# LayerNorm statistics of the first expert stage computed beside the state-space stage's output products

**Profiler page.** How to read it: one execution, slowest core, us unless ns; L and a number is a source line. 1 busy time by engine, 2 the same in 40 slices (tenths; PEclk the granted TensorE clock), 3 DMA queues, 4 the chain that set the end, 5 groups by cost and what they waited for, 6 DMA issues and landing times. The chain is left out here.

```text
span 2539.6 us, 34042 instructions
## 1 busy us (share of the span) xinstructions
PE 2335.5 (92%) x12534; PEld 1769.2 (70%) x12534; DVE 1399.0 (55%) x2483; ACT 1106.1 (44%) x1883; POOL 1120.3 (44%) x660
## 2 busy tenths in 40 slices
PE   6988999976999977999998989999999999949997
PEld 3368999963767755998896667777776777725554
DVE  4667888864222224555655865466456555453332
ACT  3466777711111113433533554646456454522211
POOL 0448999901232322442454445454545535203442
PEclk8899999987999998999999999999999999979999
DMA  3494362228221222000001100000000001054222
GB/s 113 193 372 151 105 270 84 92 96 267 65 35 30 35 38 80 1 1 1 1 1 36 40 1 19 24 1 19 1 23 1 20 9 34 1 190 134 43 43 64
DMA packets 109811, 173.53 MB, mean 68 GB/s; under 512 B 30770, under 2 KB 77874, under 8 KB 107572
## 3 DMA queue, kind: packets, MB, share of 16 engines
q1 hardware_dynamic: 94676, 150.59, 16.8%
q0 software_dynamic: 14976, 20.78, 4.8%
HBM read 122.24 MB, written 51.27 MB: 68 GB/s over the span
## 5 line engine op out<-in xcount | busy, mean ns | idle before, releaser
L668 POOL TENSOR_TENSOR mb_dbx<-mb_ud,mb_bb 128x1024 f32<-128x1024 f32 x128 | 301.8, 2363 | 81.0 <-DMA mb_dz<-mb_dbx 35.8
L528 DVE TENSOR_TENSOR_SCAN mb_h<-ps,mb_dbx 128x1024 f32<-128x1024 f32 x128 | 292.2, 2288 | 63.0 <-ACT ps L633 44.6
L2367 PE MATMUL ps<-a_eT,a_v 128*128 128x512 f32 x576 | 296.4, 596 | 4.8 <-ACT a_eT L2244 4.8
L2200 POOL TENSOR_TENSOR a_e<-a_e,a_rc 128x1024 f32<-128x1024 f32 (+5 forms) x144 | 189.1, 1320 | 247.9 <-DVE a_rc L2116 247.5
L1008 POOL DMA_INDIRECT e_acc<-e_hid,e_ids x78 | 123.7, 1586 | 371.0 <-DVE e_hid L1309 363.3
L2126 DVE TENSOR_REDUCE a_mx<-ps 128x1 f32<-128x1024 f32 (+7 forms) x256 | 192.6, 752 | 158.2 <-PE ps L2346 157.1
L2244 ACT ACTIVATE a_eT<-ps 128x512 f32<-128x512 f32 x288 | 171.2, 595 | 243.6 <-PE ps L2357 242.7
L809 PE MATMUL ps<-mb_dg,mb_hts 128*128 128x128 f32 x2048 | 251.1, 276 | 0.4
L809 PEld LDWEIGHTS ps<-mb_dg,mb_hts 128*128 128x128 f32 x2048 | 239.9, 193 | 1.9 <-issue 1.9
L1295 DVE COPY e_work<-ps 128x256 f32<-128x256 f32 x78 | 33.2, 425 | 357.3 <-PE ps L1126 357.3
L1872 POOL TENSOR_TENSOR a_elo<-a_e,a_ehi 128x1024 fp32r<-128x1024 f32 x48 | 117.8, 2453 | 221.3 <-ACT a_ehi L1725 115.8
(11 more groups left out here) (392 smaller groups left out, 5269.2 us busy)
## 6 DMA issues: line engine op xcount, KB each, us to landing
mb_bb<-mb_db_rows SPq DMA_DIRECT2D x16, 1024.0 KB, 12.9
mb_dg<-mb_ddiag SPq DMA_DIRECT2D x15, 1024.0 KB, 13.0
e_wg<-in_g SPq DMA_DIRECT2D x8, 688.0 KB, 9.9
e_wu<-in_u SPq DMA_DIRECT2D x8, 688.0 KB, 10.5
e_wd<-in_d SPq DMA_DIRECT2D x8, 640.0 KB, 10.5
mb_ddiag<-mb_dbx SPq DMA_DIRECT2D x8, 512.0 KB, 3.5
mb_xz<-mb_dxa SPq DMA_DIRECT2D x8, 512.0 KB, 3.5
mb_xz<-mb_dz SPq DMA_DIRECT2D x8, 512.0 KB, 4.4
```

What stands on the lines that cost most here:

```text
L528: dve.tensor_tensor_scan(h[:, at % 2, :], pair(at % 2), dbx[:, at % 2, :], 0.0, ALU.mult, ALU.add).then_inc(s_h, 1)
L668: pool.tensor_tensor(dbx[:, at % 2, :], ud[:, kk % 2, 0, :], bb[:, n, :], ALU.mult).then_inc(s_dbx, 1)
L2200: pool.tensor_tensor(probs(i, h), probs(i, h), rc[:, q:q + 1].to_broadcast([P, (i + 1) * P]), ALU.mult).then_inc(s["en"], 1)
L2367: mm = pe.matmul(ps[:, 6 + rows[u, i] % 2, :], v[:, j, u % 2, :], eT[:, k % ER, :], start=(j == 0), stop=(j == i))
```

**Timings so far.**

| what | value |
|---|---|
| time, median of 3 runs | 2543.26 us (2538.41 to 2549.05) |
| profiled execution: its own time, its span | 2541.39 us, 2539.6 us |
| busy share of the span: TensorE, VectorE, ScalarE, GpSimd | 92%, 55%, 44%, 44% |
| 524 to 553 us (output products): TensorE, VectorE, ScalarE busy of 29.00 us | 27.75, 13.76, 0.20 us |
| 553 to 567 us (start of the expert stage): TensorE, VectorE, ScalarE busy of 14.00 us | 5.31, 13.30, 3.47 us |
| 645 to 760 us (expert tiles): TensorE busy of 115.00 us | 115.00 us |
| landing of the expert stage's constants (issued at 552.79) and router weights (issued at 553.18) | 2.3 us, 2.5 us |

**Reference program.**

```python
h = _layernorm(x, axis=-1) * (1 + ca) + sa
x = x + ga * _L0_attn_ref(h, ...)          # state-space block (in_proj, conv, scan, out_proj)
h = _layernorm(x, axis=-1) * (1 + cb) + sb  # the LayerNorm of this case
x = x + gb * _L0_ffn_ref(h, ...)           # 8 experts, the best 2 for each token

def _layernorm(x, axis=-1, eps=1e-05):
    m = jnp.mean(x, axis=axis, keepdims=True)
    v = jnp.var(x, axis=axis, keepdims=True)
    return (x - m) / jnp.sqrt(v + eps)
```

**Change tried.** In `mamba`, VectorE now issues the `bn_stats` of tile j - 1 after it has added tile j, for tiles 0 to 13. After tile 8's addition it also makes mean and variance of the first batch element's eight tiles (`spread(0)`), and after tile 11's the reciprocal (`inverse(0)`). ScalarE takes the square root for these eight tiles at the end of its part of `mamba`. In `moe` of layer 0, VectorE begins with the scaling of tiles 0 to 7 at once. Ahead of tile 8 it makes the statistics of tiles 14 and 15, then mean, variance and reciprocal of the second batch element's eight tiles; ScalarE's first instruction there is now the square root of that half alone.

```diff
             dve.wait_ge(s_tp, 2 * NIT)
+            norm = Norm(dve, own, g, x)
             for j in range(NT):
                 dve.wait_ge(s_op, j + 1)
                 if j >= 2:
                     dve.wait_ge(s_res, j - 1)
                 own(dve.tensor_tensor(tmp[:, j % 2, :], ps[:, j % 8, 0:D], mod[:, j // TB, GA * D:(GA + 1) * D], ALU.mult))
                 dve.tensor_tensor(x[:, j, :], x[:, j, :], tmp[:, j % 2, :], ALU.add).then_inc(s_res, 1)
+                if j > 0:
+                    dve.wait_ge(s_res, j)
+                    if j < NT - 1:
+                        norm.stats(x, j - 1, 1)
+                if j == TB:
+                    norm.spread(0, False)
+                if j == TB + 3:
+                    norm.inverse(0, 1)
@@ mamba, scalar
                 if at + 2 < NIT:
                     decay(at + 2)
+            act_root(act, g, 0, 1)
@@ mamba, end
+    g.norms += 1
@@ moe, scalar
-            if hs is None:
-                act_sqrt(act, nrm, g, 1)
-            else:
-                act_root(act, g, 1, 1)
+            act_root(act, g, 1, 1)
@@ moe, vector
             if hs is None:
-                dve_rstd(dve, own, x, nrm, g, 1, False)
+                norm = Norm(dve, own, g, x)
                 for j in range(NT):
+                    if j == TB:
+                        norm.stats(x, NT - 2, 2)
+                        norm.spread(1, False)
+                        norm.inverse(1, 1)
                     ins = dve.tensor_scalar(xn[:, j, 0:D], x[:, j, :], mean[:, j:j + 1], rstd[:, j:j + 1], ALU.subtract, ALU.mult)
                     if j % 4 == 3:
                         ins.then_inc(s_nrm, 1)
```

**Forecast.** VectorE was taken to set the pace between the stages, with TensorE idle; its shortened chain and the router's earlier chain come out level, together saving 5.8 us (0.23%), giving 2537.4 us, range 2531 to 2544 us.

**After the run.** About level: a run takes 0.24% less time than it did.

| | before | after |
|---|---|---|
| median | 2543.04 us (2538.41 to 2549.05, 11 runs) | 2537.68 us (2535.14 to 2539.65, 11 runs) |
| ratio, 95% interval | | 0.9976 [0.9969, 0.9983] |
| profiled execution: its time, its span | 2541.39, 2539.6 us | 2536.3, 2534.5 us |

The kernel is faster by 0.24%: 2543.04 x 0.0024 = 6.1 us, with 4.3 to 7.9 us by the interval. The medians differ by 5.4 us and the two profiled spans by 5.1 us.

What follows compares the result with a forecast made beforehand.

Steps and rivals of the forecast that it cites:

- The expert tiles keep TensorE busy, so an earlier start reaches the end.: Expert tiles: TensorE is fully busy there, so an earlier start should reach the kernel's end whole.
- One statistic of 0.33 us fits into the 0.84 us that VectorE waits before each output tile, and the small steps are worked off by tile 14.: Output products: a 0.33 us statistic fits VectorE's 0.84 us idle; small steps of 1.5 and 1.1 us clear by tile 14.
- So the stage of the output products ends when it did.: Output products: the added VectorE work fits into its slack, so the stage's end does not move.
- VectorE's chain gets 4 us shorter, the router's chain starts 6 us earlier, both end level, and the sum is 5.8 us.: Expert stage's head: last scaling about 4 us earlier, router's chain 6 us earlier, logits' copy near 572.15; gain 5.8 us, 0.23%.
- The other way that was feared: Output products to gather: late output tiles or row traffic against expert weights; gather gains nothing, stage before ends 3 us later, 2546 us.

**Why the prediction was right, and which steps of it missed.**

- **The main cause.** The kernel became 0.24% faster (0.9976 [0.9969, 0.9983]) because VectorE's chain at the head of the first expert stage lost the statistics of 14 tiles. From that stage's first VectorE instruction to the copy of the router's logits took 25.16 us and takes 18.44 us, 6.72 us less. With only the statistics moved beside the output products, and the rest of the LayerNorm left whole, it took 20.47 us and the kernel was 0.9982 [0.9973, 0.9990] of the time before: 4.69 of the 6.72 us. With only the split into halves it took 25.86 us, and no gain can be told (0.9995 [0.9985, 1.0004]).
- **"The expert tiles keep TensorE busy, so an earlier start reaches the end."** It held, within the noise. In the two profiles the copy of the logits, the first gather and the first expert product all come 5.29 us earlier, and the span is 5.1 us shorter. That last agreement is partly luck: from the first gather to the end took between 1940.0 and 1944.7 us in six profiles of six kernels that are the same there. The measured times carry the step better. Heads shorter by 6.72, 4.69, 1.63 and -0.70 us (the whole change, the statistics alone, TensorE kept busy, the split alone) went with gains of 6.1, 4.6, 1.8 and 1.3 us by the ratios, and each head lies inside the interval of its gain.
- **"One statistic of 0.33 us fits into the 0.84 us that VectorE waits before each output tile, and the small steps are worked off by tile 14."** It held from the third tile on (before the first two VectorE waited 2.92 and 1.76 us): the wait falls to 0.51 us, is gone behind tiles 8 and 11, and is 0.51 us again at the last tile.
- **"So the stage of the output products ends when it did."** This missed in the profile: the expert stage started at 554.26 instead of 552.83 us, 1.43 us later. VectorE's added work is not the cause: the second output tile was already 1.43 us late (528.87 against 527.44) before the first statistic ran at 529.67, and the last tile was 1.42 us late (553.04 against 551.62). 0.15 us of it came from the stages before; the rest is VectorE's first two waits for TensorE, together 5.97 instead of 4.68 us, with a granted clock of 0.50 instead of 0.64 in the stretch from 522 to 526 us, after the same 2.85 us of idle time. From the start of the gate product that opens the output stage to the end of its last addition it took 31.85, 31.84 and 30.15 us in three profiles of kernels without the added statistics (before, the split alone, TensorE kept busy), and 33.13, 31.84 and 30.15 us in three of kernels with them (the whole change, the statistics alone with TensorE kept busy, the statistics alone). Those first two waits were 4.68, 4.68, 2.99, 5.97, 4.68 and 2.99 us, which accounts for the differences. So the added work does not make the stage longer; the clock's return spreads it by up to 3 us. The Trainium skill, "TensorE: Matmul & The Clock Gate", Part 1, says that the monitor behind the clock runs freely and does not start with the kernel, so that the same kernel is at the low rate for different times in different runs; these six lengths, of three values after the same idle time, agree.
- **"VectorE's chain gets 4 us shorter, the router's chain starts 6 us earlier, both end level, and the sum is 5.8 us."** The mechanism held; the size was 0.9 us too small. VectorE needed 9.38 us from the stage's start to its first pass (the passes are four products of 128x2048 that prepare rows for the experts), where about 10.1 us had been summed: to 562.4 for the last scaling, less 552.83, and 0.5 us, not named, for the casts ahead of the passes. The listed terms themselves add up to 562.1, so 0.3 us of the miss is a slip of the sum; the copy of the modulation hides behind the scalings (0.16 us), and the small steps with the root take 2.72 us instead of 2.9. The router's chain, from ScalarE's first eviction to the logits turned back, was taken over at its length of before, 13.39 us (577.96 - 564.57), and took 12.62 us (571.88 - 559.26). The two did not end level: VectorE comes last by 0.9 us.
- **What the prediction did not have: TensorE's clock.** Before, TensorE was idle 8.69 us ahead of the transposes of the scaled tiles, and the clock granted from 562.5 to 570 us was 0.67; with the whole change it is idle 1.99 us and the clock stays at 1.00. With 18 unused products put into that wait of the kernel before, the copy of the logits came 1.63 us earlier. With nine put into the kernel that has only the statistics moved, it came 1.50 us earlier, of the 2.03 us by which the whole change beats the moved statistics alone (one profile of each). So, in these profiles, the early scaling of the first half pays mostly because it keeps TensorE's idle time short. With the first half scaled early but all statistics still ahead of the scalings, TensorE stood idle 5.93 us, the clock from 562.5 to 570 us was 0.78, and the copy came no earlier.
- **The other way that was feared, the gather held up or the row traffic in the way of the expert weights.** It did not come: from the copy of the logits to the first gather takes 20.73 us in both profiles, and from there to the first transposes of gathered rows 3.09 us in both.
- The predicted 2537.4 us and the measured 2537.68 us lie closer than the steps do, which is partly luck: the head of the stage gave 0.9 us more than summed, and in the profile the stage before took back 1.4 us that were not in the sum. Whether the clock costs that on average too can't be read from three profiles of either kind; the interval of the ratio (4.3 to 7.9 us) holds both 5.3 and 6.7 us.

**What to carry to other kernels.**

When one engine does a serial piece of work at the head of a stage, look whether the stage before leaves it idle next to the data: here 0.84 us of waiting before an output tile took a 0.33 us statistic for nothing, and moving 14 of them gave 4.69 of the 6.72 us. Splitting such a piece so that the next engine starts earlier pays only if the splitting engine's own chain does not grow: with the split alone VectorE reached its first pass 2.7 us later (16.80 instead of 14.09 us after the stage's start), and nothing was gained. When an engine waits at a stage's head, count what its clock does afterwards as well as the wait.

**What the runs showed of the hardware that was not expected.**

In six profiles TensorE was idle for the same 2.85 us ahead of the output products, and VectorE's first two waits behind it were 2.99, 4.68 or 5.97 us, whether the kernel had the added statistics or not. In the kernel before the clock granted from 522 to 526 us was 0.64, with the whole change 0.50, and with the statistics alone 1.00. The length of that stage ranged with it from 30.15 to 33.13 us. A stage of 30 us can so differ by up to 3 us for no reason in its code, about half of the gain that was to be measured.

Keeping TensorE busy through the wait at the head of the expert stage, with products that nothing uses, held the clock at 1.00 in both kernels where it was tried: the first eviction then followed the first transpose by 1.10 us, where without these products it took 1.98 us in both.
